# The attention block's skip term moved from TensorE to GpSimd, with the normalised tokens in two buffers

## The chip, the cores and the metric

The kernel runs on one core of a Trainium2 chip. The metric is the device time of one execution in microseconds, and smaller is better. The names of the engines: PE is TensorE (PEld its weight loads), DVE is VectorE, ACT is ScalarE, POOL is GpSimd, SP is SyncE, which here only issues DMAs.

## What is computed

The input x has 16 sequences of 256 tokens with 128 values each. Three residual blocks are applied in turn: a mixture of experts (8 experts, each takes the 64 tokens of a sequence that score highest), an attention-like block, and the mixture of experts again.

```python
x = x + 0.5 * ffn(layernorm(x), gate_w, w1, w2)
x = x + attn(layernorm(x), W_in, b_in, log_A, B_vec, C, D)
x = x + 0.5 * ffn(layernorm(x), gate_w, w1, w2)

def attn(x, W_in, b_in, log_A, B_vec, C, D):
    u = einsum('btd,de->bte', x, W_in) + b_in
    A = -exp(log_A)
    b = u * B_vec
    h_seq = scan over t of  h[t] = A * h[t-1] + b[t]
    y = einsum('bts,sd->btd', h_seq, C)
    return y + x * D
```

The last line is what the change concerns: x there is the normalised tokens, and D is a vector of 128 values, so `x * D` is one product per element.

## The kernel before

Tokens lie on the 128 partitions: x in SBUF has 32 tiles of 128 tokens by 128 values. Four sequences are a group, and each group passes the mixture of experts twice, which gives 8 phases (0 to 3 before the attention block, 4 to 7 after it). The attention block works on pieces of CT = 4 tiles (two sequences, 128 x 512 elements), eight pieces a = 0 to 7.

Every engine runs a list of steps written out by hand, in strict order, and waits on semaphores. For one piece a of the attention block the steps are:

- `att_stats(a)` on DVE (L937 to L944), `rstd_of_att(a)` on POOL (L407, a power on 128x4), `att_norm(a)` on DVE (L948, writes the normalised tokens `za`);
- `att_turn(a)` on PE (L1576, transposes of `za` into the PSUM bank `att_ps`), `zt_copy(a)` on ACT (L631, to `zt`), `att_in_proj(a)` on PE (L1584), `bt_make(a)` on ACT (L638), `att_scan(a)` on DVE (L1019, writes `hseq`);
- `att_out_proj(a)` on PE: for each of four tiles the product of `hseq` with C (L1594), and on top of it in the same PSUM region the product of `zt` with `d_mat` (L1595). `d_mat` is the identity matrix times the row D, made once on DVE (L1009). The operands are fp32, and the profile shows two matmul records for each fp32 product: 64 for the 32 products with `d_mat`;
- `att_add(a)` on DVE (L1025) adds the bank to x.

All PE steps of the attention block use one bank, so `att_turn`, `att_in_proj`, `att_out_proj` and the later `scores(12)` (L1479) wait on the semaphores of whoever empties it (`att_bank_free`, `v_added` for `att_add`). `za` has a single buffer: `att_norm(a)` waits until `att_turn(a-1)` has read it.

POOL's list holds, beside these powers, 128 indirect DMAs `fetch(k, b)` (L416, they gather the tokens of an expert pair k, one sequence b each, into a ring of four buffers), the powers of the mixture of experts, `ffn_rstd(c)` (L397), and 15 subtractions `y_low` (L423, 128x512). SP's list transposes what was fetched (`turn_in(k)`, L289), writes rows (L272) and transposes normalised tokens (`xn_turn_dma(c)`, L280), also in strict order. The scores of the second pass of experts (`scores(8)` and later) need the results of `att_add`.

## Time and profile before

Three executions took 341.06, 341.14 and 343.47 us (median 341.14). The profiled execution took 343.89 us; its records span 341.9 us, and some 2.0 us lie around them.

| engine | busy us | share of the span |
|---|---|---|
| PE | 287.8 | 84% |
| PEld | 242.8 | 71% |
| DVE | 220.8 | 65% |
| ACT | 158.8 | 46% |
| POOL | 177.4 | 52% |

The page's view of the span in 40 equal slices (some 8.5 us each, busy tenths; PEclk is the granted TensorE clock in tenths of 2.4 GHz) shows when each engine is busy:

```profile
PE   0331068878999999999998788999999999999995
...
DVE  4759997438756897778479898788498470111213
...
POOL 3700588776007877852011068887634787781140
PEclk9999999969999999999999999999999999999999
```

POOL is idle in some stretches and nearly full in others. The attention pieces 0 to 3 are worked on from about 112 to 157 us, pieces 4 to 7 from about 174 to 229 us, both beside the experts.

### The profile page before, as it was taken

The numbers are of one execution on the slowest core, as the hardware profiler recorded it, in microseconds if no ns is written. First come the engines' busy times: TensorE is split into PE (matmuls) and PEld (weight loads), VectorE is DVE, ScalarE is ACT, GpSimd is POOL, SyncE is SP. The second block draws the span as 40 slices with busy tenths as digits, with TensorE's granted clock in tenths as the row PEclk, the third lists the DMA queues.
The fourth block names the chain that finished last, engine by engine and source line by source line (L and its number), as shares of the span: only waits on it lengthen the run. The fifth ranks groups of instructions, "written<-read, shape, count | busy, mean of one in ns | idle before, by whom it ended". The sixth has DMA issues, their size and how long they took to land.

```text
span 341.9 us, 6516 instructions
## 1 busy us (share of the span) xinstructions
PE 287.8 (84%) x2351; PEld 242.8 (71%) x2351; DVE 220.8 (65%) x809; ACT 158.8 (46%) x205; POOL 177.4 (52%) x181
## 2 busy tenths in 40 slices
PE   0331068878999999999998788999999999999995
PEld 0231027757888888888887577888888888888884
DVE  4759997438756897778479898788498470111213
ACT  3575604534553362454655313545863163365051
POOL 3700588776007877852011068887634787781140
PEclk9999999969999999999999999999999999999999
DMA  7984038975202436354500013498710354641022
GB/s 212 333 217 121 23 64 193 162 156 115 33 1 58 97 73 107 70 111 105 125 2 2 0 40 81 91 189 176 137 33 18 85 133 99 148 100 41 2 61 61
DMA packets 70495, 33.13 MB, mean 97 GB/s; under 512 B 49600, under 2 KB 66368, under 8 KB 70464
## 3 DMA queue, kind: packets, MB, share of 16 engines
q1 hardware_dynamic: 66368, 24.33, 32.0%
q0 software_dynamic: 4096, 8.40, 10.7%
q8 instruction: 18, 0.29, 0.4%
q14 instruction: 13, 0.11, 0.1%
HBM read 14.88 MB, written 6.29 MB: 62 GB/s over the span
## 4 chain that ended last, share of the span: by engine, by line
PE 73%; DVE 13%; DMA 6%; ACT 3%; issue 2%; SPq 1%; POOL 0%; DVEq 0%; ACTq 0%
PE ps L1528 31%; PE ps L1513 23%; PE ps L1546 7%; PE ps L1536 4%; DMA xt<-xn 2%; PE ps L1584 2%; DMA x<-in_L_attn_x_dram 2%; PE ps L1594 2%; PE ps L1595 2%; DVE zf L948 2%; DVE w1s L1116 1%; DMA xin<-fetched 1%; DVE idx L1068 1%; ACT yt L662 1%; DVE stats L937 1%
## 5 line engine op out<-in xcount | busy, mean ns | idle before, releaser
L416 POOL DMA_INDIRECT fetched<-rows,places x128 | 128.7, 1005 | 95.7 <-DVE places L1099 61.5
L1528 PE MATMUL ps<-hf,w2f 128*128 128x256 f32 x512 | 132.0, 386 | 2.5 <-ACT yt L662 1.4
L653 ACT ACTIVATE hf<-ps,gelu_scale 128x1024 f32<-128x1024 f32 x64 | 71.1, 1113 | 78.4 <-PE ps L1513 62.8
L1513 PE MATMUL ps<-xin,w1s 128*128 128x256 f16 x768 | 102.3, 274 | 3.5 <-DMA xin<-fetched 3.5
L1528 PEld LDWEIGHTS ps<-hf,w2f 128*128 128x128 f32 x512 | 89.7, 192 | 13.7 <-ACT hf L653 2.2
L1513 PEld LDWEIGHTS ps<-xin,w1s 128*128 128x128 f16 x768 | 74.3, 98 | 23.4 <-DMA xin<-fetched 4.2
L1125 DVE TENSOR_TENSOR yf<-ps,top_s 128x512 f32<-128x512 f32 x32 | 22.0, 689 | 41.2 <-PE ps L1536 38.0
L662 ACT ACTIVATE yt<-ps,wide_scale 128x512 f32<-128x512 f32 x32 | 21.9, 684 | 33.5 <-PE ps L1528 33.5
L1546 PEld LDWEIGHTS ps<-ys,onehot 128*128 128x128 f16 x512 | 30.9, 98 | 4.2 <-issue 1.4
L1546 PE MATMUL ps<-ys,onehot 128*128 128x128 f16 x512 | 33.4, 219 | 0.2 <-DVE ys L1132 0.2
L1109 DVE TENSOR_SCALAR onehot<-iota,idx_s 128x256 f16<-128x256 f16 x128 | 29.9, 313 | 5.0 <-PE ps L1546 4.9
L423 POOL TENSOR_TENSOR ys<-yf,ys 128x512 f16<-128x512 f32 x15 | 17.3, 1159 | 27.3 <-ACT ys L669 27.1
L1139 DVE SCALAR_TENSOR_TENSOR x<-ps,out_scale,x 128x512 f32<-128x512 f32 x16 | 11.9, 747 | 28.5 <-PE ps L1546 28.5
L669 ACT CAST ys<-yf 128x512 f16<-128x512 f32 x32 | 19.4, 617 | 23.3 <-PE ps L1546 14.5
L397 POOL TENSOR_TENSOR rstd<-var_eps,half_neg 128x4 f32<-128x4 f32 x16 | 17.5, 1094 | 11.7 <-DVE var_eps L944 11.5
L1536 PE MATMUL ps<-ident,yt 128*128 128x128 f32 x128 | 19.9, 279 | 2.2 <-ACT yt L662 2.1
L948 DVE TENSOR_SCALAR zf<-x,mv,rstd 128x128 f32<-128x128 f32 x56 | 17.2, 377 | 4.3 <-POOL rstd L397 4.2
L1536 PEld LDWEIGHTS ps<-ident,yt 128*128 128x128 f32 x128 | 15.4, 144 | 4.8 <-ACT yt L662 3.3
L407 POOL TENSOR_TENSOR rstd_a<-var_eps_a,half_neg 128x4 f32<-128x4 f32 x8 | 8.4, 1044 | 19.3 <-DVE var_eps_a L944 19.2
L937 DVE BATCH_NORM_STATS2 stats<-x 128x6 f32<-128x128 f32 x64 | 13.8, 278 | 1.9 <-DMA x<-in_L_attn_x_dram 1.9
L1594 PE MATMUL ps<-c_mat,hseq 128*128 128x128 f32 x64 | 12.6, 279 | 2.2 <-DVE hseq L1019 2.1
L1068 DVE FIND_INDEX8 idx<-top,ranked 64x8 uint32<-64x256 f32 x32 | 13.1, 410 | 0.0
(109 smaller groups left out, 273.1 us busy)
## 6 DMA issues: line engine op xcount, KB each, us to landing
rows<-xn SPq DMA_DIRECT2D x16, 256.0 KB, 3.4
w1f<-in_L_ffn_w_dram SPq DMA_DIRECT2D x2, 1024.0 KB, 10.3
fetched<-rows,places POOLq DMA_INDIRECT x128
x<-in_L_attn_x_dram SPq DMA_DIRECT2D x3, 512.0 KB, 7.1
out_dram<-x SPq DMA_DIRECT2D x3, 512.0 KB
x<-in_L_attn_x_dram SPq DMA_DIRECT2D x2, 256.0 KB, 3.0
xin<-fetched SPq DMA_TRANSPOSE x32, 3.5
out_dram<-x SPq DMA_DIRECT2D x2, 256.0 KB
```

The costliest lines, as they stand in the source:

```text
L416: nc.gpsimd.indirect_dma_start(out=fetched[:, k % RING, b, :], out_offset=None, in_=rows_d[p], in_offset=bass.IndirectOffsetOnAxis(ap=plac ...
L653: nc.scalar.activation(hf[:, n % BUFS, :], ps[:, lo:lo + 2, :].rearrange("p a s -> p (a s)"), ACT.Gelu, scale=gelu_scale[:, :]).then_inc(g ...
L662: nc.scalar.activation(yt[:, yp % 2, :, :, :], y_ps.rearrange("p (a b s) -> p b a s", a=2, b=GB), ACT.Copy, scale=wide_scale[:, :]).then_i ...
L669: nc.scalar.copy(ys[:, 0, :, yp % PAIRS, :], yf[:, yp % 2, :, :]).then_inc(y_high, 1)
L948: last = nc.vector.tensor_scalar(z[:, t, :], x[:, tiles.start + t, :], m[:, t, 0:1], r[:, t:t + 1], ALU.subtract, ALU.mult)
L1109: last = nc.vector.tensor_scalar(onehot[:, p % 3, b, q, :], iota[:, b * T:(b + 1) * T], idx_s[:, p % NG, q, b:b + 1], None, ALU.is_equal)
L1125: nc.vector.tensor_tensor(yf[:, yp % 2, :, :], turn_ps.rearrange("p (b c) -> p b c", b=GB), top_s[:, p % NG, i, :].unsqueeze(2).broadcast_ ...
L1513: last = nc.tensor.matmul(ps[:, 2 * (n % 2) + j, m * SLOTS:(m + 1) * SLOTS], w1s[:, a, e, k4 * P:(k4 + 1) * P], xin[:, n // 2 % RING, :, e ...
L1528: last = nc.tensor.matmul(dst, w2f[:, e, k4, :], hf[:, n % BUFS, slots], start=(k4 == 0), stop=(k4 == HC - 1))
L1536: last = nc.tensor.transpose(turn_ps[:, b * P:(b + 1) * P], yt[:, yp % 2, b, :, :].rearrange("p a s -> p (a s)"), ident[:, :])
L1546: last = nc.tensor.matmul(sum_of(sb_)[:, h * C:(h + 1) * C], onehot[:, p % 3, b, q, h * P:(h + 1) * P], ys[:, part, b, q, :], start=(b % 2 ...
L1594: nc.tensor.matmul(dst, hseq[:, rows], c_mat[:, :], start=True, stop=False)
```

## The change

The term `x * D` leaves TensorE. `att_out_proj` keeps the product with C alone, `d_mat` is gone, and a new POOL step `skip_add(a)` does `zd = za * D` and then `x = x + zd`, both on 128x512 fp32, with a wait of POOL on itself in between. `att_add(a)` waits for it, as both write x. Since POOL reads `za` later than PE did, `za` gets two buffers, and `att_norm(a)` now waits for `att_turn(a-2)` and `skip_add(a-2)`; `zt_copy` may reuse `zt` once the in-projection has read it. The eight `skip_add` are put into POOL's list; nothing else in any list moves.

```diff
+            def skip_add(a):
+
+                pool.wait_ge(att_in, 6 * 16)
+                pool.wait_ge(z_ready, a + 1)
+                if a > 0:
+                    pool.wait_ge(skipped, a)
+                chain.link(nc.gpsimd.tensor_tensor(zd[:, :, :], za[:, a % 2, :, :], d_row[:, :].unsqueeze(1).broadcast_to([P, CT, C]), ALU.mult))
+                xs = x[:, tiles_of(a), :]
+                nc.gpsimd.tensor_tensor(xs, xs, zd[:, :, :], ALU.add).then_inc(skipped, 1)
...
             def zt_copy(a):
                 act.wait_ge(zt_ready, a + 1)
                 if a > 1:
-                    act.wait_ge(v_ready, a - 1)
+                    act.wait_ge(u_ready, a - 1)
...
             def att_norm(a):
                 dve.wait_ge(att_rstd, a + 1)
-                if a > 0:
-                    dve.wait_ge(zt_ready, a)
-                normalise(tiles_of(a), mv_a[:, a % 2], rstd_a[:, a % 2, :], za).then_inc(z_ready, 1)
+                if a > 1:
+                    dve.wait_ge(zt_ready, a - 1)
+                    dve.wait_ge(skipped, a - 1)
+                normalise(tiles_of(a), mv_a[:, a % 2], rstd_a[:, a % 2, :], za[:, a % 2]).then_inc(z_ready, 1)
...
-                nc.vector.tensor_tensor(d_mat[:, :], ident[:, :], d_row[:, :], ALU.mult)
...
             def att_add(a):
                 dve.wait_ge(v_ready, a + 1)
+                dve.wait_ge(skipped, a + 1)
...
-                    nc.tensor.matmul(dst, hseq[:, rows], c_mat[:, :], start=True, stop=False)
-                    last = nc.tensor.matmul(dst, zt[:, a % 2, rows], d_mat[:, :], start=False, stop=True)
+                    last = nc.tensor.matmul(dst, hseq[:, rows], c_mat[:, :], start=True, stop=True)
```

First place: POOL's list from `fetch(11, 0)` on. Before (the fetches read `rows`, L407 is the power of an attention piece, here pieces 2 and 3; in brackets the semaphores waited on):

```order
L416 DMA fetched<-rows,places 128x256 [waits in_turned3,rows_out2,placed] x4
L416 DMA fetched<-rows,places 128x256 [waits in_turned0,rows_out3,placed] x4
L416 DMA fetched<-rows,places 128x256 [waits in_turned1,rows_out3,placed] x3
L407 TENSOR_TENSOR rstd_a<-var_eps_a,half_neg 128x4 [waits att_var]
L416 DMA fetched<-rows,places 128x256 [waits in_turned1,rows_out3,placed]
L416 DMA fetched<-rows,places 128x256 [waits in_turned2,rows_out3,placed] x3
L407 TENSOR_TENSOR rstd_a<-var_eps_a,half_neg 128x4 [waits att_var]
```

Now, at the same place (L426 is the fetch, L415 and L417 are `skip_add`):

```order
L426 DMA fetched<-rows,places 128x256 [waits in_turned3,rows_out2,placed] x4
L415 TENSOR_TENSOR zd<-za,d_row 128x512 [waits z_ready,att_in]
L417 TENSOR_TENSOR x<-x,zd 128x512 [waits pool_chain]
L426 DMA fetched<-rows,places 128x256 [waits in_turned0,rows_out3,placed] x2
L415 TENSOR_TENSOR zd<-za,d_row 128x512 [waits skipped,z_ready,att_in]
L417 TENSOR_TENSOR x<-x,zd 128x512 [waits pool_chain]
L426 DMA fetched<-rows,places 128x256 [waits in_turned0,rows_out3,placed] x2
L426 DMA fetched<-rows,places 128x256 [waits in_turned1,rows_out3,placed] x3
L407 TENSOR_TENSOR rstd_a<-var_eps_a,half_neg 128x4 [waits att_var]
L426 DMA fetched<-rows,places 128x256 [waits in_turned1,rows_out3,placed]
L426 DMA fetched<-rows,places 128x256 [waits in_turned2,rows_out3,placed] x2
L415 TENSOR_TENSOR zd<-za,d_row 128x512 [waits skipped,z_ready,att_in]
```

Two `skip_add` now stand ahead of the power of piece 2, and a third ahead of that of piece 3; the fourth follows a little later, ahead of `fetch(15, 2)`.

Second place: POOL's list from `fetch(17, 1)` on, where the powers of pieces 6 and 7 (L407) and of the experts' pieces 13 and 14 (L397) stand. Before:

```order
L416 DMA fetched<-rows,places 128x256 [waits in_turned1,rows_out4,placed]
L407 TENSOR_TENSOR rstd_a<-var_eps_a,half_neg 128x4 [waits att_var]
L416 DMA fetched<-rows,places 128x256 [waits in_turned1,rows_out4,placed] x2
L416 DMA fetched<-rows,places 128x256 [waits in_turned2,rows_out4,placed] x2
L407 TENSOR_TENSOR rstd_a<-var_eps_a,half_neg 128x4 [waits att_var]
L416 DMA fetched<-rows,places 128x256 [waits in_turned2,rows_out4,placed] x2
L397 TENSOR_TENSOR rstd<-var_eps,half_neg 128x4 [waits ln_var]
```

Now:

```order
L426 DMA fetched<-rows,places 128x256 [waits in_turned1,rows_out4,placed]
L415 TENSOR_TENSOR zd<-za,d_row 128x512 [waits skipped,z_ready,att_in]
L417 TENSOR_TENSOR x<-x,zd 128x512 [waits pool_chain]
L407 TENSOR_TENSOR rstd_a<-var_eps_a,half_neg 128x4 [waits att_var]
L426 DMA fetched<-rows,places 128x256 [waits in_turned1,rows_out4,placed] x2
L426 DMA fetched<-rows,places 128x256 [waits in_turned2,rows_out4,placed] x2
L407 TENSOR_TENSOR rstd_a<-var_eps_a,half_neg 128x4 [waits att_var]
L415 TENSOR_TENSOR zd<-za,d_row 128x512 [waits skipped,z_ready,att_in]
L417 TENSOR_TENSOR x<-x,zd 128x512 [waits pool_chain]
L426 DMA fetched<-rows,places 128x256 [waits in_turned2,rows_out4,placed] x2
L397 TENSOR_TENSOR rstd<-var_eps,half_neg 128x4 [waits ln_var]
```

`skip_add(5)` stands ahead of the power of piece 6, `skip_add(6)` right behind that of piece 7, and `skip_add(7)` one fetch behind the last row shown, ahead of the experts' power of piece 14. `skip_add(4)` stands ahead of `fetch(16, 0)`.

Third place: PE's list at `att_out_proj(1)`, with the experts' products around it. Before:

```order
L1594 MATMUL ps<-c_mat,hseq 128x128 [waits v_added,hseq_ready]
L1595 MATMUL ps<-d_mat,zt 128x128
L1594 MATMUL ps<-c_mat,hseq 128x128
L1595 MATMUL ps<-d_mat,zt 128x128
L1594 MATMUL ps<-c_mat,hseq 128x128
L1595 MATMUL ps<-d_mat,zt 128x128
L1594 MATMUL ps<-c_mat,hseq 128x128
L1595 MATMUL ps<-d_mat,zt 128x128
L1513 MATMUL ps<-xin,w1s 128x256 x6
```

Now (L1613 is the product with C, L1532 the experts' first product, L1547 their second, L1595 here the transpose of `att_turn(2)`):

```order
L1613 MATMUL ps<-c_mat,hseq 128x128 [waits v_added,hseq_ready]
L1613 MATMUL ps<-c_mat,hseq 128x128 x3
L1532 MATMUL ps<-xin,w1s 128x256 x6
L1547 MATMUL ps<-hf,w2f 128x256 [waits y_copied]
L1547 MATMUL ps<-hf,w2f 128x256
L1532 MATMUL ps<-xin,w1s 128x256 [waits gelu_done,in_turned3]
L1532 MATMUL ps<-xin,w1s 128x256 x5
L1595 MATMUL ps<-ident,za 128x128 [waits v_added,z_ready]
```

Four products are gone, and nothing else on PE has moved: the transpose of piece 2 still waits for its normalised tokens and for the add of piece 1.

## Rows read from the trace of the kernel before

**Rows 1.** The page, chain of work that ended last, shares of the span

```profile
PE 73%; DVE 13%; DMA 6%; ACT 3%; issue 2%; SPq 1%; POOL 0%; DVEq 0%; ACTq 0%
```

**Rows 2.** The chain in order of time, att_out_proj(1): start us, us, what

```profile
136.54 0.22 PE ps L1595 x2
```

**Rows 3.** Groups by line: line, engine, operation, forms, count; busy, mean ns; idle before

```profile
L423 POOL TENSOR_TENSOR ys<-yf,ys 128x512 f16<-128x512 f32 x15 | 17.3, 1159 | 27.3 <-ACT ys L669 27.1
```

**Rows 4.** Timeline, POOL, a wait on itself: start us, us, line, operation [idle before]

```profile
1.31 0.29 POOL L384 TENSOR_SCALAR_AFFINE_SELECT ident<-ident 128x128 f32<-128x128 f32 x1 [0.24 <-POOL ident L383]
```

**Rows 5.** Timeline, POOL, from fetch(12, 0) to its first idle time

```profile
125.62 1.35 POOL L416 DMA_INDIRECT fetched<-rows,places  x1 [0.30 <-issue]
...
134.53 1.05 POOL L407 TENSOR_TENSOR rstd_a<-var_eps_a,half_neg 128x4 f32<-128x4 f32 x1
...
140.65 1.04 POOL L407 TENSOR_TENSOR rstd_a<-var_eps_a,half_neg 128x4 f32<-128x4 f32 x1
...
155.01 1.03 POOL L397 TENSOR_TENSOR rstd<-var_eps,half_neg 128x4 f32<-128x4 f32 x1 [3.92 <-DVE var_eps L944]
```

**Rows 6.** Timeline, DVE: att_norm(2), att_add(1), att_norm(3)

```profile
135.61 1.27 DVE L948 TENSOR_SCALAR za<-x,mv_a,rstd_a 128x128 f32<-128x128 f32 x4
...
138.14 0.69 DVE L1025 TENSOR_TENSOR x<-ps,x 128x512 f32<-128x512 f32 x1
...
141.72 1.27 DVE L948 TENSOR_SCALAR za<-x,mv_a,rstd_a 128x128 f32<-128x128 f32 x4 [1.49 <-POOL rstd_a L407]
```

**Rows 7.** Timeline, PE: att_turn(2), att_turn(3), scores(9)

```profile
140.12 0.60 PE L1576 MATMUL ps<-ident,za 128*128 128x128 f32 x4
...
144.45 0.60 PE L1576 MATMUL ps<-ident,za 128*128 128x128 f32 x4
...
162.95 0.45 PE L1479 MATMUL ps<-gws,xt 128*128 128x8 f16 x12
```

**Rows 8.** Timeline, SP's queue: turn_in(15)

```profile
154.54 1.23 SPq L289 DMA_TRANSPOSE xin<-fetched  x1
```

**Rows 9.** DMA issues by line: count, median us from issue to landing

```profile
xt<-xn SPq DMA_TRANSPOSE x12, 4.3
```

**Rows 10.** Timeline, POOL: powers of piece 6, and of experts' pieces 13, 14

```profile
206.40 1.12 POOL L407 TENSOR_TENSOR rstd_a<-var_eps_a,half_neg 128x4 f32<-128x4 f32 x1
...
216.16 1.04 POOL L397 TENSOR_TENSOR rstd<-var_eps,half_neg 128x4 f32<-128x4 f32 x1
...
225.14 1.06 POOL L397 TENSOR_TENSOR rstd<-var_eps,half_neg 128x4 f32<-128x4 f32 x1
```

**Rows 11.** Timeline, DVE: att_norm(6), att_add(6), att_add(7)

```profile
207.56 1.26 DVE L948 TENSOR_SCALAR za<-x,mv_a,rstd_a 128x128 f32<-128x128 f32 x4 [0.24 <-POOL rstd_a L407]
...
220.41 0.69 DVE L1025 TENSOR_TENSOR x<-ps,x 128x512 f32<-128x512 f32 x1 [0.85 <-PE ps L1595]
...
228.28 0.69 DVE L1025 TENSOR_TENSOR x<-ps,x 128x512 f32<-128x512 f32 x1 [0.78 <-PE ps L1595]
```

**Rows 12.** Timeline, PE: att_turn(6), att_in_proj(7), scores(12)

```profile
212.27 0.60 PE L1576 MATMUL ps<-ident,za 128*128 128x128 f32 x4
...
221.73 1.02 PE L1584 MATMUL ps<-zt,w_in 128*128 128x512 f32 x2
...
229.60 0.45 PE L1479 MATMUL ps<-gws,xt 128*128 128x8 f16 x12
```

**Rows 13.** Timeline, one-hot builds on DVE without and with a POOL subtraction beside them

```profile
264.46 1.65 DVE L1109 TENSOR_SCALAR onehot<-iota,idx_s 128x256 f16<-128x256 f16 x8
...
275.57 1.16 POOL L423 TENSOR_TENSOR ys<-yf,ys 128x512 f16<-128x512 f32 x1
...
275.62 3.52 DVE L1109 TENSOR_SCALAR onehot<-iota,idx_s 128x256 f16<-128x256 f16 x8
```

**Rows 14.** Windows: stretch, length, PE, PEld, DVE, ACT, POOL busy (x), PEclk, DMA, GB/s

```profile
66.00:70.00 4.00, 1.63 (x23) 1.00 (x21) 0.00 (x0) 1.11 (x1) 3.07 (x4) 0.92 1.14 145
...
72.00:74.00 2.00, 2.00 (x9) 1.56 (x7) 1.04 (x5) 1.07 (x1) 1.42 (x2) 0.50 0.46 127
```

More of the change, by code:

```diff
@@ L115, in macaron_kernel @@
         d_row = sb("d_row", [P, C])
-        d_mat = sb("d_mat", [P, C])
         b_in = sb("b_in", [P, 1])
@@ L152, in macaron_kernel @@
         xt = sb("xt", [P, 2, CT, 2, P], FP16)
-        za = sb("za", [P, CT, C])
+        za = sb("za", [P, 2, CT, C])
+        zd = sb("zd", [P, CT, C])
         zt = sb("zt", [P, 2, CT * P])
@@ L227, in macaron_kernel @@
         att_var, att_rstd, z_ready = sem("att_var"), sem("att_rstd"), sem("z_ready")
-        zt_ready, zt_copied, u_ready, bt_ready = sem("zt_ready"), sem("zt_copied"), sem("u_ready"), sem("bt_ready")
+        skipped, zt_ready, zt_copied, u_ready, bt_ready = sem("skipped"), sem("zt_ready"), sem("zt_copied"), sem("u_ready"), sem("bt_ready")
         hseq_ready, v_ready, v_added = sem("hseq_ready"), sem("v_ready"), sem("v_added")
@@ L482, in _ @@
             fetch(11, 3)
+            skip_add(0)
             fetch(12, 0)
             fetch(12, 1)
+            skip_add(1)
             fetch(12, 2)
@@ L493, in _ @@
             fetch(14, 1)
+            skip_add(2)
             fetch(14, 2)
@@ L500, in _ @@
             fetch(15, 1)
+            skip_add(3)
             fetch(15, 2)
@@ L506, in _ @@
             rstd_of_att(5)
+            skip_add(4)
             fetch(16, 0)
@@ L513, in _ @@
             fetch(17, 1)
+            skip_add(5)
             rstd_of_att(6)
@@ L519, in _ @@
             rstd_of_att(7)
+            skip_add(6)
             fetch(18, 2)
@@ L523, in _ @@
             fetch(19, 0)
+            skip_add(7)
             fetch(19, 1)
@@ L1575, in att_turn @@
                 for t in range(CT):
-                    last = nc.tensor.transpose(att_ps[:, t * P:(t + 1) * P], za[:, t, :], ident[:, :])
+                    last = nc.tensor.transpose(att_ps[:, t * P:(t + 1) * P], za[:, a % 2, t, :], ident[:, :])
                 last.then_inc(zt_ready, 1)
```

## The prediction

> **What bounds the kernel now.** I read the chain of work that ended last first: PE carries 73% of it, DVE 13% and POOL rounds to 0% [rows 1]. In order of time the same chain shows what one removed pair of records is worth: 0.22 us for the two passes of one product with `d_mat` [rows 2]. So TensorE is the bound nearly everywhere, and the removed products lie on its path. But every list is in strict order, so the second question is who feeds TensorE in the stretches where the change works. Here the timelines of POOL and DVE count. From 125.62 us to 151.09 us (155.01 less the 3.92 us idle ahead of it) POOL never waits for anybody: its first idle time since then is that 3.92 us [rows 5]. Its powers come when its queue reaches them, not when their input is ready. And at 141.72 us DVE has waited 1.49 us for such a power [rows 6]. A queue that hardly shows in the chain is thus one step away from being the bound.
>
> **What the change removes.** Eight `att_out_proj` lose four products each: 8 x 4 x 0.22 = 7.1 us of TensorE, 0.89 us per piece. It is a gain only where TensorE, and not its supplier, sets the time. The one 128x128 product that makes `d_mat` leaves DVE; it has a quarter of the elements of the add that takes 0.69 us [rows 6], and I take it as nothing.
>
> **What it adds, and its price.** No row shows a POOL operation on two 128x512 fp32 operands. The nearest is the subtraction of 128x512, two operands too, at 1.159 us [rows 3]. From below: the power on only 128x4 takes 1.05 us [rows 5], and I take 0.85 us as the least that one of the new operations could cost. From above: one that has to share with DVE, 1.4 us, as the fetch that took 1.35 us [rows 5]. I take 1.16 us, the row with the same shape. The wait of POOL on itself between the two costs 0.24 us [rows 4]. With the gap of 0.30 us ahead of a fetch (its idle time in [rows 5]) already there, a `skip_add` between two fetches adds about 0.04 + 1.16 + 0.24 + 1.16 + 0.16 - 0.30 = 2.46 us to POOL's queue; the 0.04 and 0.16 are my estimates of the gaps around a computation. With the bounds it is 1.9 to 3.0 us. Call it c.
>
> The Trainium skill speaks against this use of the engine: "GPSIMD Engine Reference", section "Engine selection", calls it about half as fast as VectorE for operations with two inputs. Its section "Elementwise — side-by-side cycle accounting" has 4497 ns for an add of 2048 fp32 values per partition; a quarter of that is an estimate of 1.12 us for 512, and with it c would be 2.4 us instead of 2.46.
>
> **First half, pieces 0 to 3.** `skip_add(0)` and `skip_add(1)` stand ahead of the power of piece 2, a third ahead of that of piece 3, a fourth ahead of `fetch(15, 2)`. All inputs are ready by then, so it is the queue that counts. The power of piece 2 moves from 134.53 by 2c = 4.9 to 139.45 us and ends at 140.5 [rows 5]. DVE waits there, at `att_norm(2)`, which started at 135.61. Behind it in DVE's list stand the statistics of piece 3 and `att_add(1)`, whose end lies 3.2 us behind the start of the norm (138.14 + 0.69 - 135.61, [rows 6]). So `att_add(1)` ends at 143.75, and TensorE, which needs its bank for `att_turn(2)`, starts that at 143.9, 0.15 us later, instead of 140.12 [rows 7]: +3.8 us, though two products of pieces 0 and 1 have let it arrive 1.8 us earlier, at 138.3. It stands still for 5.6 us.
>
> The power of piece 3 moves by 3c = 7.4 from 140.65 to 148.03 and ends at 149.1. `att_norm(3)` takes 1.27 us [rows 6] and ends at 150.4. `att_turn(3)` starts at 150.55 instead of 144.45 [rows 7]: +6.1 us. From there TensorE runs freely and wins back 2 x 0.89 in the two `att_out_proj` that follow: +4.3 us.
>
> One more wait hangs on SP. `fetch(15, 3)` ended at 151.09 and now ends 4c = 9.84 later, at 160.93. `turn_in(15)`, issued at 154.54, 3.45 us after it [rows 8], stands in SP's list ahead of the transpose that `scores(9)` reads. Issued at 164.4, with 1.23 us for itself, about 0.4 us for a rows write and 4.3 us to landing for the next transpose [rows 9], it gives 170.3, against an arrival of TensorE at 162.95 + 4.3 = 167.25 [rows 7]: a wait of 3 us. If the transfers land sooner, since they are less crowded, there is none. I take 1 us. First half: **+5.3 us**.
>
> From 175 to 205 us POOL idles, so `skip_add(4)` is hidden behind the search for the top tokens. It costs 2.56 us on POOL alone. The products that `att_out_proj(4)` loses win nothing, as the step behind waits for DVE.
>
> **Second half, pieces 4 to 7** (times as before, without the shift of the first half). `skip_add(5)` stands ahead of the power of piece 6: from 206.40 it goes to 209.0, its end to 210.1 [rows 10], and `att_norm(6)` from 207.56 to 210.15 [rows 11]. Again 3.2 us to the end of the following add, 213.35, and `att_turn(6)` starts at 213.5 instead of 212.27 [rows 12]: +1.2 us. Two steps more, `skip_add(6)` among them, and the experts' power of piece 13 moves by 2c + 0.1 from 216.16 to 221.3 and ends at 222.35 [rows 10]. Behind it DVE has a norm (1.27) and three operations of 0.69, the last of them `att_add(6)`: 222.4 + 1.27 + 3 x 0.69 = 225.7, against 220.41 + 0.69 before [rows 11]. `att_in_proj(7)` starts at 225.8 instead of 221.73 [rows 12]: +4.1 us. With `skip_add(7)` the power of piece 14 moves by 3c + 0.2, from 225.14 to 232.75, and ends at 233.8 [rows 10]. The norm and `att_add(7)` end at 235.8 (before: 228.28 + 0.69, [rows 11]), and `scores(12)`, which needs the bank, starts at 235.95 instead of 229.60 [rows 12]: **+6.3 us**. The power of piece 15 is late by the same 3c and delays the transposes for `scores(14)` and `scores(15)`; TensorE is late as much, so at most 1 us more, taken as 0.1.
>
> **Sum.** 5.3 + 6.3 + 0.1 = 11.7 us on the span of 341.9. In c it is about 6c - 3, so 8.4 to 15 us for c from 1.9 to 3.0. The profiled execution, 343.89 us with 2.0 us around its span, is 2.75 us above the median of the runs. The difference is a property of that execution and I put the sum on the median: 341.14 + 11.7 = 352.8, rounded to **353 us**.
>
> Two effects go either way within this sum. A DVE scalar operation that starts beside a POOL operation is held until that one ends: eight one-hot builds take 1.65 us alone and 3.52 us beside the subtractions [rows 13]. The Trainium skill has this rule ("Advanced Engine Details and Errata", section "Mode Summary": the second port of VectorE is shared with GpSimd, and they block each other), and this trace agrees with its 3.52 us. Sixteen new operations can hold DVE by up to about 0.9 us each, mostly where DVE waits for POOL anyway: 0 to 3 us in all.
>
> **The rivals.**
>
> - *Faster: POOL's work is hidden.* The bank is free and the tokens are ready in time, and TensorE keeps what it loses: 341.1 - 6 or 7 = 335 us. POOL's share of 52% speaks for it, and its idle time from 155 us on. Its full queue from 125.62 to 151.09 us speaks against it [rows 5]. By 6c - 3 it decides at c = 0.5 us, less than one of the two operations.
> - *Slower, but by half as much.* If each operation takes 0.85 us, or DVE and TensorE have slack that I do not see at one of the three stalls (`att_turn(3)`, `att_in_proj(7)`, `scores(12)`), 3 to 8 us are left: 344 to 349 us.
> - *The clock falls too.* From 66 to 70 us TensorE was busy for 1.63 of 4 us, and at 72 to 74 us its granted clock stood at 0.50, 1.2 GHz [rows 14]. The new pauses of 5.6 and about 3.7 us may do the same. Half speed for some 5 us costs 2.5 us. Behind each pause stands another wait that would swallow most of it, so I expect 0 to 2, and 356 to 360 us if nothing swallows it. The Trainium skill has the rule in "TensorE: Matmul & The Clock Gate", section "What's actually happening": an idle array goes to the lower of its two levels. By it that rival would be sure to see the clock fall, though not to pay for it.
> - *No change:* the 7.1 us won and what POOL delays cancel, at 341 us; it needs c near 0.5.
>
> **How the numbers follow.** The forecast, 349 to 358 us, has a chance of 0.62; slower by half as much 0.17; the clock on top of it 0.08; faster 0.09; no change 0.04. The likeliest case gives 353. The range must leave out no more than 2 in 10: it takes in the forecast and most of its two neighbours, 345 to 359, and leaves out faster, no change and the ends. About 1% is what a measurement of this kernel can tell from no change. Faster by over 1%: 0.09. Within 1%: 0.04. Slower by over 1%: 0.87.
>
> **What would show it.** Right: the power of piece 2 some 4.9 us later behind the same predecessors, DVE idle ahead of `att_norm(2)` for 4 to 5 us with the power as the releaser, TensorE idle ahead of `att_turn(2)` by over 4 us, then ahead of `att_turn(3)`, `att_in_proj(7)` and `scores(12)` by 2 to 4 us; `skip_add` at 1.16 us for each operation. Wrong: no such waits on TensorE, or powers that come on time. A granted clock of 0.5 behind 144 us would show the third rival.

## The result, and the profile after

| | median of its runs | ratio to the kernel before, 95% interval | profiled execution, span |
|---|---|---|---|
| before | 342.31 us | | 343.89 us, 341.9 us |
| changed | 362.55 us | 1.0574 [1.0522, 1.0625] | 359.49 us, 357.7 us |
| predicted | 353 us (345 to 359) | | |

The change costs 20.2 us, 5.7%. The direction was forecast; the size was not: 11.7 us were expected, and the result lies outside the range. (The executions of one kernel differ by up to 2.6%, and a ratio leaves disturbed ones out, so it need not be the quotient of two medians to the last digit.) The changed kernel's trace is that of the fastest of its four executions, 3.1 us below their median.

The page of the changed kernel, section 1 (busy us, share of the span, count) and section 4 (the chain that ended last):

```profile
PE 288.2 (81%) x2287; PEld 238.0 (67%) x2287; DVE 234.0 (65%) x808; ACT 159.2 (45%) x205; POOL 200.2 (56%) x197
...
PE 32%; POOL 12%; issue 10%; DVE 4%; DMA 2%; ACT 1%; POOLq 0%; DVEq 0%; SPq 0%
PE ps L1547 15%; PE ps L1532 10%; POOL fetched L426 6%; PE ps L1565 4%; PE ps L1555 2%; POOL zd L415 2%; DMA xt<-xn 2%; POOL rstd L397 2%; DVE zf L966 1%; POOL x L417 1%; POOL rstd_a L407 1%; PE ps L1498 0%; DVE x L1158 0%; ACT yt L680 0%; DVE yf L1144 0%
```

In [rows 1] PE carried 73% of the chain and POOL rounded to nothing. These shares add up to only 61%, since this chain is followed back no further than 136.56 us, so PE's 32% cannot be set against the 73%. But in the stretch that it covers POOL has 12% of the span, most of it fetches and powers, not the new operations: there the chain runs through POOL's queue. DVE has one instruction less than before and yet is busy for 13.2 us more (220.8 before), which we come back to.

The groups by line, of the changed kernel (columns as in [rows 3]): what the new operations take.

```profile
L417 POOL TENSOR_TENSOR x<-x,zd 128x512 f32<-128x512 f32 x8 | 11.5, 1435 | 0.6
L415 POOL TENSOR_TENSOR zd<-za,d_row 128x512 f32<-128x512 f32 x8 | 10.2, 1273 | 1.6 <-issue 1.4
```

1.27 us each (the median of both; the additions' mean is drawn up by one of 2.28 us), where the prediction took 1.16 from the subtraction of [rows 3].

Two traces of one program are shifted against each other before they are compared. The first step that the change touches, `att_turn(0)`, started 2.85 us earlier in the changed kernel's execution (117.32 against 120.17 us), since the execution of before had lost that much between 68 and 82 us, ahead of all that the change touches: TensorE waits there 2.29 us for a transpose, at 71.11 us, where the changed kernel's execution has no wait at the same step, and its slow clock [rows 14] lasts longer. Delays below are start after, less start before, plus 2.85. PE's timeline of the changed kernel (start us, us, operation, idle time before it and what ended it), at the steps of the prediction:

```profile
117.32 0.60 PE L1595 MATMUL ps<-ident,za 128*128 128x128 f32 x4
...
142.17 1.09 PE L1595 MATMUL ps<-ident,za 128*128 128x128 f32 x4 [4.88 <-DVE x L1044]
149.28 0.60 PE L1595 MATMUL ps<-ident,za 128*128 128x128 f32 x4
...
159.72 1.13 PE L1613 MATMUL ps<-c_mat,hseq 128*128 128x128 f32 x8 [1.78 <-DVE x L1044]
168.00 0.44 PE L1498 MATMUL ps<-gws,xt 128*128 128x8 f16 x12
...
213.40 1.16 PE L1613 MATMUL ps<-c_mat,hseq 128*128 128x128 f32 x8 [2.64 <-DVE hseq L1037]
233.64 2.07 PE L1603 MATMUL ps<-zt,w_in 128*128 128x512 f32 x2 [4.64 <-DVE x L1044]
242.11 0.44 PE L1498 MATMUL ps<-gws,xt 128*128 128x8 f16 x12
...
256.99 0.45 PE L1498 MATMUL ps<-gws,xt 128*128 128x8 f16 x12 [1.76 <-DMA xt<-xn]
```

They are `att_turn(0)`, `(2)`, `(3)`, `att_out_proj(3)`, `scores(9)`, `att_out_proj(5)`, `att_in_proj(7)`, `scores(12)` and `scores(15)`. Against [rows 7] and [rows 12], and against the last column, an experiment told below, in which the new operations touch nothing large:

| delay of the step, us | forecast | changed kernel | e4: short powers instead |
|---|---|---|---|
| att_turn(2) | 3.8 | 4.9 | 4.0 |
| att_turn(3) | 6.1 | 7.7 | 6.2 |
| att_out_proj(3) | 5.2 | 8.7 | 5.4 |
| scores(9) | 5.3 | 7.9 | 6.0 |
| att_in_proj(7) | 9.4 | 14.8 | 10.3 |
| scores(12) | 11.6 | 15.4 | 13.0 |
| scores(15) | 11.7 | 18.5 | 16.2 |
| end of the span | 11.7 | 18.6 | 16.2 |

DVE is idle ahead of `att_norm(2)` and `att_norm(3)` for POOL's powers, as forecast. Of TensorE's four forecast stalls, two are there, ahead of `att_turn(2)` and `att_in_proj(7)`. Ahead of `att_turn(3)` and `scores(12)` it has no idle time in this trace: both steps are late, but TensorE was busy until then, at half its clock at first, and from `att_turn(2)` to `att_turn(3)` took 7.11 us where it had taken 4.33. In their place stand three stalls that were not forecast, ahead of `att_out_proj(3)`, `att_out_proj(5)` and `scores(15)`. POOL's and DVE's timelines of the changed kernel:

```profile
137.83 1.05 POOL L407 TENSOR_TENSOR rstd_a<-var_eps_a,half_neg 128x4 f32<-128x4 f32 x1
...
146.43 1.04 POOL L407 TENSOR_TENSOR rstd_a<-var_eps_a,half_neg 128x4 f32<-128x4 f32 x1
...
153.91 1.28 POOL L415 TENSOR_TENSOR zd<-za,d_row 128x512 f32<-128x512 f32 x1
155.26 1.27 POOL L417 TENSOR_TENSOR x<-x,zd 128x512 f32<-128x512 f32 x1
```

```profile
138.91 1.26 DVE L966 TENSOR_SCALAR za<-x,mv_a,rstd_a 128x128 f32<-128x128 f32 x4 [5.08 <-POOL rstd_a L407]
...
147.51 1.27 DVE L966 TENSOR_SCALAR za<-x,mv_a,rstd_a 128x128 f32<-128x128 f32 x4 [3.54 <-POOL rstd_a L407]
...
152.64 3.98 DVE L966 TENSOR_SCALAR zf<-x,mv,rstd 128x128 f32<-128x128 f32 x4 [0.42 <-POOL rstd L397]
...
210.76 2.58 DVE L1037 TENSOR_TENSOR_SCAN hseq<-decay,bt 128x256 f32<-128x256 f32 x2 [0.22 <-issue]
...
227.82 3.96 DVE L966 TENSOR_SCALAR zf<-x,mv,rstd 128x128 f32<-128x128 f32 x4 [1.86 <-POOL rstd L397]
```

The powers of pieces 2 and 3 are late by 6.2 us (137.83 - 134.53 + 2.85) and 8.6 us, where 2c = 4.9 and 3c = 7.4 were forecast [rows 5]. And three rows of DVE are new. The norm at 152.64 us has four operations that took 1.27 us together in [rows 6]; here they take 3.98 us. One by one, the first two take 0.34 us each, as usual. The third starts at 153.16 us and takes 2.12 us, until the multiplication of `skip_add(3)` ends (153.91 + 1.28 = 155.19). The fourth starts at 155.20 us and takes 1.41 us, until the addition ends (155.26 + 1.27 = 156.53). The same, with 2.12 and 1.41 us again, happens at 227.82 us with `skip_add(7)`, and a pair of scans takes 2.58 us at 210.76 us.

### The profile page after: what moved, and what is told of

Same layout as the page of the kernel before. It is cut to its first block, busy times and chain, and to the rows that moved or that the text cites. A ratio compares the mean times of both kernels' runs of the same rounds, so it can differ in the third digit from the quotient of the medians.

```text
span 357.7 us, 6419 instructions
## 1 busy us (share of the span) xinstructions
PE 288.2 (81%) x2287; PEld 238.0 (67%) x2287; DVE 234.0 (65%) x808; ACT 159.2 (45%) x205; POOL 200.2 (56%) x197
## 4 chain that ended last, share of the span: by engine, by line
PE 32%; POOL 12%; issue 10%; DVE 4%; DMA 2%; ACT 1%; POOLq 0%; DVEq 0%; SPq 0%
PE ps L1547 15%; PE ps L1532 10%; POOL fetched L426 6%; PE ps L1565 4%; PE ps L1555 2%; POOL zd L415 2%; DMA xt<-xn 2%; POOL rstd L397 2%; DVE zf L966 1%; POOL x L417 1%; POOL rstd_a L407 1%; PE ps L1498 0%; DVE x L1158 0%; ACT yt L680 0%; DVE yf L1144 0%
## 5 line engine op out<-in xcount | busy, mean ns | idle before, releaser
L426 POOL DMA_INDIRECT fetched<-rows,places x128 | 130.0, 1015 | 87.8 <-DVE places L1118 54.4
L1547 PE MATMUL ps<-hf,w2f 128*128 128x256 f32 x512 | 132.4, 387 | 3.1 <-ACT yt L680 1.9
L1532 PE MATMUL ps<-xin,w1s 128*128 128x256 f16 x768 | 103.5, 276 | 3.7 <-DMA xin<-fetched 3.7
L1547 PEld LDWEIGHTS ps<-hf,w2f 128*128 128x128 f32 x512 | 89.8, 192 | 14.3 <-ACT hf L671 2.2
L1532 PEld LDWEIGHTS ps<-xin,w1s 128*128 128x128 f16 x768 | 74.7, 99 | 26.0 <-DMA xin<-fetched 5.4
L1565 PE MATMUL ps<-ys,onehot 128*128 128x128 f16 x512 | 34.2, 222 | 0.7 <-DVE x L1158 0.5
L966 DVE TENSOR_SCALAR zf<-x,mv,rstd 128x128 f32<-128x128 f32 x56 | 22.5, 469 | 6.8 <-POOL rstd L397 6.8
L397 POOL TENSOR_TENSOR rstd<-var_eps,half_neg 128x4 f32<-128x4 f32 x16 | 17.5, 1094 | 9.2 <-DVE var_eps L962 8.7
L966 DVE TENSOR_SCALAR za<-x,mv_a,rstd_a 128x128 f32<-128x128 f32 x32 | 12.1, 446 | 10.1 <-POOL rstd_a L407 10.1
L407 POOL TENSOR_TENSOR rstd_a<-var_eps_a,half_neg 128x4 f32<-128x4 f32 x8 | 8.3, 1035 | 18.7 <-DVE var_eps_a L962 18.6
L635 ACT CAST xn<-zf 128x512 f16<-128x512 f32 x14 | 8.7, 618 | 15.5 <-DVE zf L966 15.5
L955 DVE BATCH_NORM_STATS2 stats<-x 128x6 f32<-128x128 f32 x64 | 13.8, 277 | 1.3 <-DMA x<-in_L_attn_x_dram 1.3
```

The lines of the kernel that those rows point to most:

```text
L397: nc.gpsimd.tensor_tensor(rstd[:, c % 2, :], var_eps[:, c % 2, :], half_neg[:, :], ALU.pow).then_inc(ln_rstd, 1)
L426: nc.gpsimd.indirect_dma_start(out=fetched[:, k % RING, b, :], out_offset=None, in_=rows_d[p], in_offset=bass.IndirectOffsetOnAxis(ap=plac ...
L966: last = nc.vector.tensor_scalar(z[:, t, :], x[:, tiles.start + t, :], m[:, t, 0:1], r[:, t:t + 1], ALU.subtract, ALU.mult)
L1532: last = nc.tensor.matmul(ps[:, 2 * (n % 2) + j, m * SLOTS:(m + 1) * SLOTS], w1s[:, a, e, k4 * P:(k4 + 1) * P], xin[:, n // 2 % RING, :, e ...
L1547: last = nc.tensor.matmul(dst, w2f[:, e, k4, :], hf[:, n % BUFS, slots], start=(k4 == 0), stop=(k4 == HC - 1))
L1565: last = nc.tensor.matmul(sum_of(sb_)[:, h * C:(h + 1) * C], onehot[:, p % 3, b, q, h * P:(h + 1) * P], ys[:, part, b, q, :], start=(b % 2 ...
```

## The experiments

Three theories were put against each other. **Q**, the queue: the time of `skip_add` in POOL's strict list makes the powers late, as the prediction summed up. **P**: beside that, POOL's large operations and DVE's operations on SBUF hold each other. **T**: the transposes for `scores(14)` and `scores(15)` come later than TensorE does, a term that the prediction took as 0.1 us. Medians stand against those of the kernel before on the same chips. The first four ran against 341.58 us.

**e1: what TensorE's lost products are worth.** From the changed kernel:

```diff
-            def skip_add(a):
...
-            skip_add(0)
...
-                    dve.wait_ge(skipped, a - 1)
...
-                dve.wait_ge(skipped, a + 1)
```

> The changed kernel without skip_add: neither TensorE nor GpSimd adds the term x*D, which is left out of the output. What is left is only what TensorE gains. Theory Q (GpSimd's queue): 1 to 2% faster than the kernel before, 334 to 338 us, since GpSimd's powers stand where they stood before and TensorE has 32 products less. A rival, that TensorE's lost products are worth nothing because it waits for suppliers anyway: 341 us.

Measured: 342.23 us, ratio 1.0007 [0.9961, 1.0053]. The 32 products were worth nothing, although by [rows 2] they cost 7.1 us of TensorE. The trace shows where the gain went. Up to `scores(12)` TensorE had won 3.4 us (224.94 against 229.60 us, with `att_turn(0)` 1.27 us earlier). At `scores(15)` 0.4 us of it was left (239.70 against 241.38). From PE's timeline and the chain in order of time of e1:

```profile
239.70 0.46 PE L1478 MATMUL ps<-gws,xt 128*128 128x8 f16 x12 [1.68 <-DMA xt<-xn]
```

```profile
229.76 1.05 POOL rstd L397
230.84 1.28 DVE zf L948 x4
...
233.96 5.69 DMA xt<-xn
```

TensorE waits for the transpose of tokens 15, which hangs on POOL's last power (229.76 us), the norm behind it, and 5.69 us from issue to landing. The kernel before hides this line of suppliers just barely. Its rows, not shown yet, from the timelines of SP's queue and PE:

```profile
237.16 1.26 SPq L280 DMA_TRANSPOSE xt<-xn  x1
```

```profile
236.64 0.44 PE L1479 MATMUL ps<-gws,xt 128*128 128x8 f16 x12
238.61 0.45 PE L1479 MATMUL ps<-gws,xt 128*128 128x8 f16 x12
241.38 0.45 PE L1479 MATMUL ps<-gws,xt 128*128 128x8 f16 x12
```

The same transpose is issued at 237.16 and used at 241.38 us without a wait, 4.2 us later. Whatever makes TensorE faster than POOL and SP around 230 us is lost here, and whatever makes them slower is paid in full.

**e2 and e3: the halves apart.** A set of pieces keeps `skip_add`, the others have their product back:

```diff
+        d_mat = sb("d_mat", [P, C])
+        POOLED = (0, 1, 2, 3)
...
-                    last = nc.tensor.matmul(dst, hseq[:, rows], c_mat[:, :], start=True, stop=True)
+                    last = nc.tensor.matmul(dst, hseq[:, rows], c_mat[:, :], start=True, stop=a in POOLED)
+                    if a not in POOLED:
+                        last = nc.tensor.matmul(dst, zt[:, a % 2, rows], d_mat[:, :], start=False, stop=True)
```

with `(4, 5, 6, 7)` in e3.

> GpSimd has the skip additions of pieces 0 to 3 alone; pieces 4 to 7 have their product with d_mat on TensorE again. The prediction's sum gives +5.3 us over the kernel before (about 347 us). The reading of the trace of the changed kernel gives +7.9 us (about 350 us) for the same stretch. If the excess over the prediction came from the second half alone, this would be at +5.3.

> GpSimd has the skip additions of pieces 4 to 7 alone. The prediction's sum gives +6.4 us over the kernel before (about 348 us); the reading of the trace of the changed kernel gives +10.7 us (about 352 us). If the two halves are independent, this excess and that of the first half add to that of the whole change, about 18 to 20 us.

Measured: e2 350.16 us (+8.6), ratio 1.0253 [1.017, 1.0336]; e3 350.58 us (+9.0), ratio 1.0282 [1.0178, 1.0386]. Forecast were 5.3 and 6.4. By their medians both halves cost about 3 us more than the sum (four runs each; the interval of e3, 6.1 to 13.2 us, still takes in its 6.4), and together, 17.6 us, nearly what the whole change does. The missing microseconds are not those of one place.

**e4: the same time in POOL's queue, without the large operands.**

```diff
-                chain.link(nc.gpsimd.tensor_tensor(zd[:, :, :], za[:, a % 2, :, :], d_row[:, :].unsqueeze(1).broadcast_to([P, CT, C]), ALU.mult))
-                xs = x[:, tiles_of(a), :]
-                nc.gpsimd.tensor_tensor(xs, xs, zd[:, :, :], ALU.add).then_inc(skipped, 1)
+                chain.link(nc.gpsimd.tensor_tensor(zd[:, 0, 0:5], ones[:, 0:5], ones[:, 5:10], ALU.pow))
+                nc.gpsimd.tensor_tensor(zd[:, 1, 0:5], ones[:, 0:5], ones[:, 5:10], ALU.pow).then_inc(skipped, 1)
```

> The two operations of each skip_add replaced by two powers on 128x5 elements of scratch, a little over 1 us each, so GpSimd's queue is delayed nearly as before but nothing large is read or written by it; the term x*D is left out of the output. Theory Q (only the time in the queue counts): as the changed kernel, or less by 6 times the small difference of the durations: 359 to 362 us. Theory P (the large operations and VectorE's norms, scans and other operations hold each other, about 6 us of the loss): 353 to 356 us.

Measured: 358.76 us (+17.2), ratio 1.0542 [1.0432, 1.0653], between the two expectations, 3.0 us less than the changed kernel's +20.2, and with an interval that overlaps its. So the time alone doesn't decide for P. The trace is clearer. Groups by line of e4, POOL and DVE:

```profile
L415 POOL TENSOR_TENSOR zd<-ones 128x5 f32<-128x5 f32 x8 | 10.9, 1359 | 1.6 <-issue 1.4
L416 POOL TENSOR_TENSOR zd<-ones 128x5 f32<-128x5 f32 x8 | 10.4, 1299 | 0.7
```

```profile
L965 DVE TENSOR_SCALAR zf<-x,mv,rstd 128x128 f32<-128x128 f32 x56 | 17.1, 374 | 12.7 <-POOL rstd L397 12.6
...
L1036 DVE TENSOR_TENSOR_SCAN hseq<-decay,bt 128x256 f32<-128x256 f32 x16 | 10.2, 678 | 0.9 <-ACT bt L655 0.9
L965 DVE TENSOR_SCALAR za<-x,mv_a,rstd_a 128x128 f32<-128x128 f32 x32 | 9.3, 358 | 13.4 <-POOL rstd_a L407 13.3
```

And the same groups of DVE in the changed kernel:

```profile
L966 DVE TENSOR_SCALAR zf<-x,mv,rstd 128x128 f32<-128x128 f32 x56 | 22.5, 469 | 6.8 <-POOL rstd L397 6.8
...
L1037 DVE TENSOR_TENSOR_SCAN hseq<-decay,bt 128x256 f32<-128x256 f32 x16 | 13.2, 862 | 1.2 <-ACT bt L656 1.0 <-issue 0.2
...
L966 DVE TENSOR_SCALAR za<-x,mv_a,rstd_a 128x128 f32<-128x128 f32 x32 | 12.1, 446 | 10.1 <-POOL rstd_a L407 10.1
```

The stand-ins take as long as the real operations (21.3 us in all, against 21.7), so the queue is delayed as much. DVE's norms and scans need 5.4 + 3.0 + 2.8 = 11.2 us less. The norm beside `skip_add(3)`, of 3.98 us above, takes in e4:

```profile
152.01 1.27 DVE L965 TENSOR_SCALAR zf<-x,mv,rstd 128x128 f32<-128x128 f32 x4 [0.42 <-POOL rstd L397]
```

2.7 us less, and `att_out_proj(3)`, whose bank waits for DVE's list behind it, is late by 5.4 us instead of 8.7. In the table above, e4 follows the prediction's sum within 0.7 us up to `scores(9)`, where TensorE also has the wait for its transpose that was forecast as 1 us:

```profile
166.45 0.46 PE L1497 MATMUL ps<-gws,xt 128*128 128x8 f16 x12 [1.31 <-DMA xt<-xn]
```

So Q had the right size there, and P is what was missing in the first half.

**e10, e13: how the cost grows.** e10 leaves only the multiplication in each `skip_add`:

```diff
-                chain.link(nc.gpsimd.tensor_tensor(zd[:, :, :], za[:, a % 2, :, :], d_row[:, :].unsqueeze(1).broadcast_to([P, CT, C]), ALU.mult))
-                xs = x[:, tiles_of(a), :]
-                nc.gpsimd.tensor_tensor(xs, xs, zd[:, :, :], ALU.add).then_inc(skipped, 1)
+                nc.gpsimd.tensor_tensor(zd[:, :, :], za[:, a % 2, :, :], d_row[:, :].unsqueeze(1).broadcast_to([P, CT, C]), ALU.mult).then_inc(skipped, 1)
```

> skip_add without its addition: only the multiplication is left on GpSimd, so the term x*D is left out of the output, and each skip_add takes half as long. If the cost grows in proportion to the time in GpSimd's queue: 342 + half of 20 = 352 us. If there is slack of a microsecond or more at each of the stalls, it is less than half: 345 to 349 us.

Measured: 349.1 us (+6.6 to 342.47), ratio 1.0253 [1.017, 1.0336]. With no operation the cost is 0 (e1), with one 7 to 9 us, with two 20: there is a little slack, but no threshold that saves one operation. The prediction's rule "6c - 3" has -3 us without `skip_add`; that is the gain that e1 doesn't show. Since e10 halves both the time in the queue and the large operands' work, it does not tell Q from P.

e13 is as e2 with `POOLED = (4,)`, the one addition that was called hidden.

> Only skip_add(4) is on GpSimd; the other seven pieces keep their product on TensorE. The prediction had this one hidden behind the search for the top tokens: no difference to the kernel before, 341.5 to 342.5 us. Rival: its operations hold VectorE in the search, +1 to +2.5 us.

Measured: 341.5 us beside 342.85, ratio 0.9972 [0.9939, 1.0004]. It is hidden, and so is the doubled buffer, which e13 has too.

**e8, e9, e12: the last transposes.** e8 moves one power of the changed kernel, and e9 does the same to e1:

```diff
+            ffn_rstd(15)
             fetch(21, 0)
             fetch(21, 1)
-            ffn_rstd(15)
```

> The changed kernel with the power of piece 15 (the experts' norm) moved ahead of two fetches in GpSimd's list; nothing else differs. Theory T (behind the last powers the end is set by the transposes that scores(15) waits for, 1.76 us in the changed kernel's trace): the wait goes and the time falls by about 2 us to 360 to 361 us. Rival (scores(15) would be as late without it, since TensorE's other waits take its place): 362.5 us, within 1 us.

> As e1 (no skip_add and no products with d_mat; the term x*D is left out of the output), with the power of piece 15 two fetches earlier. In e1 TensorE was 3 us ahead of the kernel before at scores(12) and lost it in a wait of 1.68 us ahead of scores(15) and in what led to it. Theory T: 2 us faster than e1, about 340 us. Rival, that TensorE's lost products are worth nothing wherever they stand: 342 us as e1.

Measured: e8 359.56 us, ratio 1.0522 [1.0469, 1.0574] (before: 342.47), 3.0 us below the changed kernel's median, but by ratios only half a per cent, and the intervals overlap. In its trace the power is early (244.03 us, 246.56 in the changed kernel's), but the rows of tokens 15 are sent as late as before (250.13 and 250.32 us), since ScalarE's copy of them now comes last, and `scores(15)` still waits 1.12 us. e9: 339.35 us, ratio 0.9933 [0.9895, 0.9971]. With the power two fetches earlier, the time is below the kernel before by 0.3 to 1.1%, where e1 was at no difference; the two intervals overlap by a tenth of a per cent. It fits that part of what TensorE wins in e1 stays as soon as this one line of suppliers gives way. The kernel before with that power moved alone was not run; TensorE has no wait ahead of `scores(15)` there, so it should gain nothing, but that is argued.

e12 issues two transposes ahead of the rows' writes on SyncE, in the changed kernel:

```diff
+            xn_turn_dma(14)
             rows_write(14)
-            xn_turn_dma(14)
+            xn_turn_dma(15)
             rows_write(15)
-            xn_turn_dma(15)
```

> The changed kernel with the transposes of tokens 14 and 15 issued on SyncE ahead of the writes of their rows instead of behind them. Theory T (the transpose of tokens 15, 6.2 us from issue to landing, adds up to 3 us behind scores(12)): it is issued 0.4 us earlier and shares the DMA engines with less, so the wait of 1.76 us ahead of scores(15) shrinks or goes, 360.5 to 361.5 us. Rival: the transfer takes as long beside the fetches whatever the order, 362.5 us.

Measured: 359.26 us beside 342.85, ratio 1.0513 [1.043, 1.0597]. The chain in order of time, of the changed kernel and then of e12:

```profile
246.56 1.06 POOL rstd L397
...
247.65 1.28 DVE zf L966 x4
...
250.77 6.17 DMA xt<-xn
```

```profile
252.01 5.17 DMA xt<-xn
```

The transpose lands in 5.17 us instead of 6.17, and the wait ahead of `scores(15)` falls from 1.76 to 0.84 us. That is T, or a part of it; by the ratio alone, whose interval overlaps the changed kernel's, it would not be shown.

**e14, e16, e15: both terms on one chip.** e14 is the changed kernel again, e16 has the edits of e8 and e12 together, e15 those and e4's powers.

> The changed kernel once more, as the reference of this comparison on one chip: 362 us, +20 us to the kernel before.

> The changed kernel with both edits against late transposes: the power of piece 15 ahead of two fetches (as e8) and the transposes of tokens 14 and 15 ahead of the writes of their rows (as e12). Theory T: +17.5 to +18.5 us to the kernel before, 1.5 to 3 us less than the changed kernel on the same chip. Rival: as the changed kernel, within 1 us.

> Both suspected terms taken away: two powers on 128x5 elements of scratch in place of each skip_add's two large operations (as e4; the term x*D is left out of the output), and the edits of e16. If the account is complete, what is left is the queue's delay that the prediction summed up, +11.7 us to the kernel before, or up to +14 us. If the two terms are not the cause, it stays at +17 us or more.

Measured, beside 341.62 us of the kernel before:

| | median | more than before | ratio, 95% interval |
|---|---|---|---|
| e14, changed kernel | 362.04 us | +20.4 us | 1.0572 [1.0522, 1.0622] |
| e16, transposes earlier | 360.15 us | +18.5 us | 1.0528 [1.0486, 1.057] |
| e15, and no large operands | 355.4 us | +13.8 us | 1.038 [1.0331, 1.0429] |

T is worth 1.9 us in the medians (the intervals overlap), and the traces agree: from `scores(12)` to `scores(15)` TensorE takes 14.84 us in e14, 12.74 in e16 and 11.78 in the kernel before. P is worth 4.7 us, and here the intervals lie apart. What is left is 13.8 us, 13.0 by the ratio, where the prediction's sum was 11.7.

Part of P's 4.7 us can come by way of TensorE's clock. In e16 the held norm makes TensorE wait 2.18 us ahead of `att_out_proj(3)`, and behind that wait the granted clock falls. PE's timeline and a window of e16 (columns as in [rows 14]):

```profile
158.56 1.54 PE L1613 MATMUL ps<-c_mat,hseq 128*128 128x128 f32 x8 [2.18 <-DVE x L1044]
```

```profile
160.00:162.00 2.00, 2.00 (x7) 1.36 (x7) 1.97 (x10) 0.00 (x0) 1.04 (x1) 0.50 0.38 109
```

From there to `scores(8)` TensorE takes 6.11 us. In the trace of the changed kernel and in that of e14 the wait is as long or nearly (1.78 and 2.17 us), the clock stays at 1.00, and the same way takes 4.45 and 4.44 us. So 1.7 us come or do not come from one execution to the next: of the profiled executions e8, e12, e16 and e2 have them. e15 has no wait at this step.

What is left in e15 fits the prediction's sum better than the medians say. By the same reckoning as in the table of delays (`att_turn(0)` at 118.37 us, a shift of 1.80) e15's execution is late by 5.3 us at `scores(9)` and by 12.0 us at `scores(12)`, where 5.3 and 11.6 were forecast. Most of the rest is TensorE's clock. TensorE stood still for 3.38 us ahead of `scores(12)` (239.81 us), and needed 9.66 us from there to `scores(13)`, which took 7.04 us before. PE's timeline and the windows of e15:

```profile
239.81 0.36 PE L1497 MATMUL ps<-gws,xt 128*128 128x8 f16 x8 [3.38 <-DVE x L1043]
...
249.47 0.45 PE L1497 MATMUL ps<-gws,xt 128*128 128x8 f16 x12
```

```profile
240.00:242.00 2.00, 2.00 (x19) 1.60 (x16) 1.93 (x13) 0.72 (x2) 1.31 (x3) 0.50 0.12 37
242.00:244.00 2.00, 2.00 (x8) 1.29 (x8) 1.84 (x8) 0.72 (x1) 1.80 (x2) 0.50 0.12 33
```

**e6, e11, e7: can the order pay for it?** e6 keeps the additions of pieces 0 to 4 on POOL and moves the powers ahead in its list, and on SyncE the transpose of tokens 8 ahead of the fetched rows' of expert 14. The additions of pieces 0 and 1 move ahead as well and still stand before the power of piece 2, but that power now has five fetches fewer in front of it; those of pieces 2 and 3 now stand behind the powers of pieces 3, 8 and 9. The core of it:

```diff
-            turn_in(14)
             xn_turn_dma(8)
             rows_write(8)
-            turn_in(15)
+            turn_in(14)
...
+            rstd_of_att(2)
             fetch(12, 2)
             fetch(12, 3)
             fetch(13, 0)
             fetch(13, 1)
+            rstd_of_att(3)
             fetch(13, 2)
-            rstd_of_att(2)
+            ffn_rstd(8)
             fetch(13, 3)
+            ffn_rstd(9)
             fetch(14, 0)
             fetch(14, 1)
             skip_add(2)
             fetch(14, 2)
-            rstd_of_att(3)
             fetch(14, 3)
-            ffn_rstd(8)
+            skip_add(3)
```

> The skip additions of pieces 0 to 4 alone on GpSimd, with GpSimd's powers moved ahead of fetches and of skip_add, and on SyncE the transpose of tokens 8 ahead of the fetched rows' and those of 15 behind the transpose of tokens 11. If the delay of the powers is what costs (queue theory), most of the 8.6 us that pieces 0 to 3 cost is gone: 338 to 343 us. If the work itself collides (operations of GpSimd and VectorE that hold each other), 346 us or more.

> The kernel before with GpSimd's and SyncE's order of e6 and no skip_add at all: the control for e6. If the order by itself costs or gains nothing, it is at 342 us, and e6 at 344.0 shows what the additions of pieces 0 to 4 still cost, about 1.5 us; if it gains, 338 to 341 us, that cost is as much larger.

> As e6, with the additions of pieces 6 and 7 on GpSimd too, that of piece 6 behind the power of piece 13 and that of piece 7 behind the fetches of expert 19; piece 5 stays on TensorE. Queue theory: the powers of pieces 14 and 15 are still behind two additions, about 2 x 2.5 us late, of which TensorE and VectorE pass on most: 347 to 349 us. If the place in the list decided and not the amount: 344 us as e6.

Measured: e6 344.0 us beside 342.47, ratio 1.0052 [1.0008, 1.0096]. e11, the control (e6's order, no `skip_add`): 342.74 us beside 342.85, ratio 0.9961 [0.9915, 1.0007]. e7: 350.37 us beside 342.85, ratio 1.0165 [1.0098, 1.0233]. Of the 2.5% that pieces 0 to 3 cost in e2, e6 has 0.5% left, or 0.9% against its control: the additions themselves are cheap, and what costs is when they stand in the queue. e6 does not part Q from P, since it removes most of both. Its powers come in time, and in its trace no norm is held in this stretch; one pair of scans is, with 2.33 us. Its median, 344.0 us, lies 1 us above the range expected of Q and 2 us below that of the collision. In e7 two additions of the second half stand ahead of the powers of pieces 14 and 15, and its ratio puts it 5.7 us above the kernel before, where 5 to 7 us were expected. No version with `skip_add` ahead of a power beats the kernel before, and of those with full output none is measurably faster than it.

## Why the prediction was wrong in size

- *Direction and mechanism: right in the main.* POOL's powers come late behind `skip_add`, DVE is idle ahead of `att_norm(2)` (5.08 us, forecast 4 to 5), TensorE is idle ahead of `att_turn(2)` (4.88 us, forecast 5.6) and `att_in_proj(7)` (4.64 us), and `skip_add(4)` is hidden (e13). With short powers in the queue and the late transposes eased (e15) the delay is the forecast one up to `scores(12)`, and e6 shows it from the other side. Idle time ahead of `att_turn(3)` and `scores(12)`, which was named as a sign too, did not come.
- *Price of one skip_add: right within some 0.1 us where no VectorE operation holds it, its parts less so.* 1.27 us for each operation instead of 1.16, but gaps a little smaller: 137.83 - 134.53 + 2.85 = 6.2 us for the first two, of which about 1 is the addition that took 2.28 us beside a scan of 2.29; the third adds 2.5 us (8.6 - 6.2), where c was 2.46.
- *The step that failed: "0 to 3 us in all, mostly where DVE waits for POOL anyway", put into the sum as nothing.* [rows 13] had shown the hold, and the prediction had its size per operation. It did not look at which DVE instruction would stand beside each `skip_add`. Those of pieces 3, 5 and 7 stand beside norms and scans that TensorE waits for: a norm of 1.27 us becomes 3.98 and 3.96, a pair of scans 2.58. That of piece 0 is itself held by a pair of scans. Together that is worth 4.7 us (e16 to e15), up to 1.7 of them by way of the clock. The operations of DVE and POOL are held in turn: the third operation of the norm sits out the multiplication, and the fourth the addition. The Trainium skill has a rule for this, "SBUF — State Buffer", section "Who interferes with whom": where a VectorE instruction needs the pair of ports that it shares with GpSimd, one of the two has the pair for a whole instruction and the other blocks. The trace agrees with its 1.41 us for the fourth operation, which ends with the addition. The third, by its record, started 0.75 us before the multiplication that it then sat out, which no run here explains. The forecast had cited such a rule and then priced it at zero.
- *The term of 0.1 us for the transposes before scores(14) and scores(15)* measured 3.1 us in the trace (18.5 - 15.4), of which the edits of e16 take away about 2 us (1.9 in the medians, 2.1 in the traces). "TensorE is late as much" was wrong by more than a microsecond in the power, and the transfer takes 5.2 to 6.2 us from issue to landing where TensorE had used it after 4.2 us before. The prediction had applied the median of [rows 9], 4.3 us, at `scores(9)`, and no price at all here, where the line had no slack left.
- *What TensorE wins back: taken at 0.89 us per piece,* and seen so in the first half (from `att_out_proj(3)` to `scores(9)` 8.28 us instead of 9.11), but over the whole kernel nothing of it is left in e1. The rival "faster, 335 us" rested on those 6 to 7 us, and with e1 at 342.2 us it could not have come true with these lists even if POOL's work had been free.
- *The clock.* It did fall: windows of the changed kernel, the first two stretches behind the stall at 137 to 142 us, then those around `att_in_proj(7)`:

```profile
142.00:144.00 2.00, 1.83 (x9) 1.55 (x10) 1.91 (x10) 0.58 (x1) 1.92 (x2) 0.50 0.66 131
144.00:146.00 2.00, 2.00 (x7) 1.62 (x6) 0.00 (x0) 0.00 (x0) 1.84 (x2) 0.50 0.29 70
```

```profile
234.00:236.00 2.00, 2.00 (x5) 0.66 (x5) 1.51 (x10) 0.20 (x1) 1.69 (x2) 0.50 1.85 151
```

  A granted clock of 0.50, 1.2 GHz, after TensorE had stood still for 4.88 and 4.64 us. In these two places it cost little, as forecast: `att_turn(3)` started at 149.28 us, 0.5 us behind the end of its norm (147.51 + 1.27), and `scores(12)` at 242.11 us, 0.5 us behind the end of `att_add(7)` (240.92 + 0.68). But where no later wait swallowed it, it cost 1.7 us behind `att_out_proj(3)` in e16 (e8 and e12 have the same) and 9.66 - 7.04 = 2.6 us behind `scores(12)` in e15. So the rival "the clock falls too", to which the forecast gave 0.08, came true in part, behind a stall that the forecast did not have. It may be part of why the median of the changed kernel is 3.1 us above the execution that was traced, 359.49 us.

What stays open: in e15's execution 0.4 us at `scores(12)` are beyond the forecast sum, and in its median 1.3 to 2.1 us; the clock accounts for 2.6 us in the one execution that was traced, and what it costs in the others no trace shows. T's size is known to about a microsecond.

## What to carry to other kernels

Before work goes to an idle GpSimd, ask two things of the trace: which short result stands behind the new work in its strict list, and which VectorE instruction on SBUF stands beside it at that time; here the first cost 12 to 14 us and the second almost 5. Put the short results that others wait for early in the list, and long work behind them where it can stand there: with such an order the first additions cost 0.5% instead of 2.5%. And work taken from the busiest engine is worth something only up to the next supplier without slack, so follow each supply line of that engine to the end before counting the gain.
